# Macaron block on eight cores: the second bias is spread behind five tiles of layer one, tile zero is made in two column halves, filler matmuls become single, the output leaves in four stores

## What was changed

The orders of all five engines are rewritten. `spread_b2` stands behind `up 0 0-4`; `up 0 0` waits for the first unit of 256 tokens, multiplies those columns, and waits for the second unit only before the other half. `warm` is one identity matmul and no longer two; 45 of them and 8 `rewarm` stand in the order, where 22 and 4 stood. `rewarm 2-3` moves behind `up 2 2`, `up 2 3-4` ahead of `project 2-3`, and `rewarm 4-7` behind the last `down`. On DVE `norm 3` stands ahead of `up 0 3`. Each of four 128-token tiles is stored by itself as soon as it is ready, where two stores took two tiles each. The lists of the attention's steps (cut below) are interleaved anew as well, with no step left out.

```diff
--- before.py
+++ after.py
@@ -110,56 +110,57 @@
 ORDER_TEXT = {
     "pe": """
-    warm 0-1, transpose 0-1, warm 2, spread_b2, warm 3-4, up 0 0-5, transpose 2-3, up 0 6, down 0 0 0, up 0 7,
-    up 1 0-2, down 0 0 1, down 0 1 0-1, down 0 2 0-1, down 0 3 0-1, up 1 3-5, transpose 4-5, up 1 6-7, qkv 0 0-3,
-    down 1 0 0-1, down 1 1 0-1, down 1 2 0-1, down 1 3 0-1, values 0 0-1, warm 5-6, transpose 6-7, warm 7-9,
-    maxima 0 0-1, qkv 1 0-1, warm 10-11, values 1 0, qkv 1 2, values 1 1, maxima 0 2-3, warm 12-13, maxima 0 4-5,
-    qkv 1 3, warm 14-16, maxima 1 0, max_rows 0, maxima 1 1, warm 17-18, maxima 1 2-4, warm 19-20, maxima 1 5,
-    maxima 2 0-1, scores 0, maxima 2 2, scores 1, maxima 2 3-4, warm 21, maxima 2 5, maxima 3 0, sums 0, max_rows 1,
...
-    scores 40-41, project 0-1, scores 42-43, sums 40-42, scores 44-45, sums 43, transpose 8, scores 46-47,
-    sums 44-47, up 2 0, select, rewarm 0-3, up 2 1-2, project 2-3, up 2 3-7, down 2 0 0-1, transpose 9,
-    down 2 1 0-1, up 3 0-7, down 3 0 0-1, down 3 1 0-1
+    warm 0-2, transpose 0, warm 3-4, transpose 1, warm 5-8, up 0 0-4, spread_b2, up 0 5, transpose 2-3, up 0 6-7,
+    down 0 0 0, up 1 0-1, down 0 0 1, down 0 1 0-1, down 0 2 0-1, down 0 3 0-1, up 1 2-5, transpose 4-5, up 1 6-7,
+    qkv 0 0-3, down 1 0 0-1, down 1 1 0-1, down 1 2 0-1, down 1 3 0-1, values 0 0-1, warm 9-11, transpose 6-7,
+    warm 12-16, maxima 0 0-1, qkv 1 0-1, warm 17, values 1 0, qkv 1 2, maxima 0 2-3, warm 18-28, maxima 0 4-5,
+    qkv 1 3, values 1 1, warm 29, max_rows 0, maxima 1 0-1, warm 30-34, maxima 1 2-4, warm 35-38, maxima 1 5,
+    maxima 2 0-1, scores 0, maxima 2 2, scores 1, maxima 2 3, warm 39-40, maxima 2 4-5, warm 41-43, maxima 3 0-1,
...
+    sums 42-43, scores 46, transpose 8, scores 47, sums 44-47, up 2 0, select, rewarm 0-1, up 2 1-2, rewarm 2-3,
+    up 2 3-4, project 2-3, up 2 5-7, down 2 0 0-1, transpose 9, down 2 1 0-1, up 3 0-7, down 3 0 0-1, down 3 1 0-1,
+    rewarm 4-7
     """,
     "dve": """
-    stats 0-1, norm 0-1, split_w1 0, transpose 0-1, split_w1 1-2, stats 2, split_w1 3, stats 3, up 0 1-2, norm 2,
-    up 0 3, norm 3, transpose 2, up 0 4, transpose 3, up 0 5-7, down 0 1 1, stats 4, down 0 3 1, stats 5, up 1 1-2,
-    norm 4-5, up 1 3-4, transpose 4-5, up 1 5-7, qkv 0 0-3, down 1 1 1, stats 6, down 1 3 1, stats 7, norm 6-7,
...
-    maxima 4 0-13, maxima 5 0-13, maxima 6 0-13, maxima 7 0-8, attention 0 0, maxima 7 9-13, attention 0 1,
-    attention 1 0, project 0-1, stats 8, norm 8, transpose 8, low_rows, tail 0-1, up 2 1, project 2-3, up 2 2,
-    stats 9, up 2 3-7, norm 9, transpose 9, down 2 0 1, down 2 1 1, up 3 1-7, down 3 0 1, down 3 1 1
+    stats 0-1, norm 0-1, split_w1 0, transpose 0-1, split_w1 1-3, stats 2-3, up 0 1-2, norm 2-3, up 0 3,
+    transpose 2-3, up 0 4-7, down 0 1 1, down 0 3 1, up 1 1, stats 4-5, up 1 2, norm 4-5, up 1 3-4, transpose 4-5,
+    up 1 5-7, qkv 0 0-3, down 1 1 1, stats 6, down 1 3 1, stats 7, norm 6-7, transpose 6-7, maxima 0 0-1, qkv 1 0-2,
...
+    maxima 7 0-13, attention 0 0-1, attention 1 0, project 0-1, stats 8, norm 8, transpose 8, low_rows, tail 0-1,
+    up 2 1-2, project 2-3, up 2 3-4, stats 9, up 2 5-7, norm 9, down 2 0 1, transpose 9, down 2 1 1, up 3 1-7,
+    down 3 0 1, down 3 1 1
     """,
     "act": """
-    split_w1 0, transpose 0-1, spread_b2, split_w1 1-3, up 0 0-3, weight 4, up 0 4, transpose 2, weight 5,
-    transpose 3, up 0 5, weight 6, up 0 6-7, weight 7-8, up 1 0-4, transpose 4-5, up 1 5-7, qkv 0 0, parts 0 0,
...
+    split_w1 0, transpose 0-1, split_w1 1-3, up 0 0-3, weight 4, spread_b2, up 0 4, weight 5, transpose 2-3, up 0 5,
+    weight 6, up 0 6-7, weight 7-8, up 1 0-4, transpose 4-5, up 1 5-7, qkv 0 0, parts 0 0, qkv 0 1-2, parts 0 1-2,
...
     """,
     "pool": """
-    constants, norm 0-3, weight 4-8, mask_rows, base 0-1, norm 4-5, base 2, parts 0 0-3, base 3, norm 6-7,
-    parts 1 0-1, split_max 0, parts 1 2-3, split_max 1, own_rows 0-1, split_max 2-5, picks, split_max 6-7,
-    attention 0 0-1, norm 8, base 8, norm 9, base 9
+    constants, norm 0-3, weight 4-8, mask_rows, base 0-3, norm 4-5, parts 0 0-3, norm 6-7, parts 1 0-2, split_max 0,
+    parts 1 3, split_max 1, own_rows 0, picks, own_rows 1, split_max 2-7, attention 0 0-1, norm 8, base 8, norm 9,
+    base 9
     """,
     "sp": """
     keep 0 0 0-2, keep 0 1 0-2, keep 0 2 0-2, keep 0 3 0-2, load_keys 0 0, load_queries 0 0-1, load_keys 0 1-3,
-    keep 1 0 0-2, keep 1 1 0-1, load_queries 0 2, keep 1 1 2, keep 1 2 0-2, keep 1 3 0-2, load_queries 0 3,
-    load_keys 1 0, load_queries 1 0, sums 3, load_queries 1 1, load_keys 1 1, sums 7, load_keys 1 2,
-    load_queries 1 2, sums 11, load_queries 1 3, load_keys 1 3, sums 15, sums 23, gather 0-3, sums 31, gather 4-5,
-    sums 39, gather 6, store 0-1
+    keep 1 0 0-2, keep 1 1 0-2, load_queries 0 2, keep 1 2 0-2, keep 1 3 0-2, load_queries 0 3, load_keys 1 0,
+    load_queries 1 0, sums 3, load_queries 1 1, load_keys 1 1, sums 7, gather 0, load_keys 1 2, sums 11,
+    load_queries 1 2-3, load_keys 1 3, sums 15, sums 23, gather 1-2, sums 31, gather 3-5, sums 39, gather 6,
+    store 0-3
     """,
 }
 
@@ -440,8 +441,8 @@
                     sp.dma_start(dst[rows, c, grp // 2, :], src).then_inc(o_loaded[KT * c + grp // 2], 16)
 
             def store(c):
-                sp.wait_ge(out_ready, 2 * c + 2)
-                sp.dma_start(out_v[:, 2 * c:2 * c + 2], x2[:, 2 * c:2 * c + 2]).then_inc(out_stored, 16)
+                sp.wait_ge(out_ready, c + 1)
+                sp.dma_start(out_v[:, c], x2[:, c]).then_inc(out_stored, 16)
 
             def load_x(e):
                 sp.dma_start(x1[:, 2 * e:2 * e + 2], x_v[:, 2 * e:2 * e + 2]).then_inc(x_loaded[e], 16)
@@ -464,7 +465,7 @@
             for name, *which in ORDER["sp"]:
                 if name in does:
                     does[name](*which)
-            sp.wait_ge(out_stored, 16 * 2)
+            sp.wait_ge(out_stored, 16 * OT)
 
         @block.gpsimd
         def _(pool):
@@ -879,12 +880,17 @@
                 if f == 0 and m % (MT // W1) == 0:
                     pe.wait_ge(w1_lo, m // (MT // W1) + 1)
                 if m == 0:
-                    pe.wait_ge(xt_lo, (2, 4, 9, 10)[f])
+                    pe.wait_ge(xt_lo, (1, 4, 9, 10)[f])
                 bank_free("up", f, m)
                 t, cols = (f, slice(0, CH)) if f < 2 else (0, ffn_cols(f))
-                for k in range(KT):
-                    last = mm3(hid_ps(f, m), lambda p: w1[:, p, k, P * m:P * (m + 1)], lambda p: xt[t][:, p, k, cols],
-                               k == 0, k == KT - 1)
+                pieces = [slice(0, QH), slice(QH, CH)] if (f, m) == (0, 0) else [cols]
+                for n, piece in enumerate(pieces):
+                    if n:
+                        pe.wait_ge(xt_lo, 2)
+                    out = hid_ps(f, m)[:, piece] if len(pieces) > 1 else hid_ps(f, m)
+                    for k in range(KT):
+                        last = mm3(out, lambda p: w1[:, p, k, P * m:P * (m + 1)], lambda p: xt[t][:, p, k, piece],
+                                   k == 0, k == KT - 1)
                 last.then_inc(hid_done, 1)
 
             def spread_b2():
@@ -1031,8 +1037,7 @@
 
             def warm(_):
 
-                for n in range(2):
-                    nc.tensor.matmul(pv_ps[:, n, 0:P], ident[:], ident[:], start=True, stop=True)
+                nc.tensor.matmul(pv_ps[:, 0, 0:P], ident[:], ident[:], start=True, stop=True)
 
             does = dict(transpose=transpose, spread_b2=spread_b2, up=up, down=down, qkv=qkv, values=values, maxima=maxima, max_rows=max_rows, scores=scores,
                         sums=sums, select=select, project=project, warm=warm, rewarm=warm)
```

More of the change, by code:

```diff
@@ L128 @@
-    scores 34, maxima 7 13, scores 35, sums 32, scores 36-37, max_rows 7, sums 33-36, scores 38-39, sums 37-39,
-    scores 40-41, project 0-1, scores 42-43, sums 40-42, scores 44-45, sums 43, transpose 8, scores 46-47,
-    sums 44-47, up 2 0, select, rewarm 0-3, up 2 1-2, project 2-3, up 2 3-7, down 2 0 0-1, transpose 9,
-    down 2 1 0-1, up 3 0-7, down 3 0 0-1, down 3 1 0-1
+    warm 0-2, transpose 0, warm 3-4, transpose 1, warm 5-8, up 0 0-4, spread_b2, up 0 5, transpose 2-3, up 0 6-7,
+    down 0 0 0, up 1 0-1, down 0 0 1, down 0 1 0-1, down 0 2 0-1, down 0 3 0-1, up 1 2-5, transpose 4-5, up 1 6-7,
@@ new lines @@
+    qkv 0 0-3, down 1 0 0-1, down 1 1 0-1, down 1 2 0-1, down 1 3 0-1, values 0 0-1, warm 9-11, transpose 6-7,
+    warm 12-16, maxima 0 0-1, qkv 1 0-1, warm 17, values 1 0, qkv 1 2, maxima 0 2-3, warm 18-28, maxima 0 4-5,
+    qkv 1 3, values 1 1, warm 29, max_rows 0, maxima 1 0-1, warm 30-34, maxima 1 2-4, warm 35-38, maxima 1 5,
+    maxima 2 0-1, scores 0, maxima 2 2, scores 1, maxima 2 3, warm 39-40, maxima 2 4-5, warm 41-43, maxima 3 0-1,
+    scores 2, max_rows 1, scores 3, maxima 3 2-4, sums 0-3, max_rows 2, maxima 3 5, maxima 4 0-1, scores 4-5,
@@ new lines @@
```

(43 more changed lines are left out.)

## What the kernel has to compute

```python
x = x + 0.5 * ffn(layernorm(x))      # 256 -> 1024 -> 256, exact gelu, biases b1 and b2
x = x + attention(layernorm(x))      # 4 sequences of 1024 tokens, 16 heads, causal, half of each head rotated
x = x + 0.5 * ffn(layernorm(x))      # the same weights as the first
```

## The kernel as it stood

| | before |
|---|---|
| median of 3 runs | 185.11 us (184.77 to 199.38) |
| the profiled execution | 185.07 us |
| its span, slowest core | 183.3 us (cores 181.0 to 183.3) |
| PE busy | 172.5 us, 94% |
| DVE busy | 130.0 us, 71% |
| ACT busy | 98.2 us, 54% |
| POOL busy | 54.9 us, 30% |
| granted clock of the cores | 0.997 to 1.0 |
| the chain that ended last | PE 77%, DVE 7%, DMA 6%, ACT 2%, issue 2%, POOL 2% |

### Profiler output for the unedited kernel

How to read it: one execution, slowest core, us unless ns; L and a number is a source line. 1 busy time by engine, 2 the same in 40 slices (tenths; PEclk the granted TensorE clock), 3 DMA queues, 4 the chain that set the end, 5 groups by cost and what they waited for, 6 DMA issues and landing times.

```text
span 183.3 us, 4165 instructions; the slowest of 8 cores (181.0 to 183.3 us)
## 1 busy us (share of the span) xinstructions
PE 172.5 (94%) x1650; PEld 143.2 (78%) x1650; DVE 130.0 (71%) x243; ACT 98.2 (54%) x177; POOL 54.9 (30%) x106
## 2 busy tenths in 40 slices
PE   6989699999899999999969999999999999999993
PEld 6868588998699999987846776576665767999992
DVE  2487996038884857778969899888999438773440
ACT  3077887107854113251446665678667886481830
POOL 7504673895113450223451010201004350023000
PEclk9999999999999999999999999999999999999999
DMA  4999400096025767856652564201311010000101
GB/s 128 229 313 301 172 6 0 0 95 18 2 87 206 212 132 180 271 176 147 138 139 46 141 141 103 87 5 42 103 59 34 30 32 0 4 0 0 61 0 57
DMA packets 21453, 17.85 MB, mean 97 GB/s; under 512 B 2137, under 2 KB 20922, under 8 KB 21434
## 3 DMA queue, kind: packets, MB, share of 16 engines
q1 hardware_dynamic: 20130, 17.05, 33.6%
q0 software_dynamic: 1088, 0.49, 4.4%
q10 hardware_dynamic: 216, 0.05, 0.1%
HBM read 11.87 MB, written 6.16 MB: 98 GB/s over the span
## 4 chain that ended last, share of the span: by engine, by line
PE 77%; DVE 7%; DMA 6%; ACT 2%; issue 2%; POOL 2%; SPq 1%; ACTq 1%; POOLq 0%
PE ring L832 30%; PE bank L832 12%; PE ring L959 8%; PE pv_ps L1007 8%; PE bank L988 8%; PE pv_ps L1035 4%; DMA o_sb<-in_b 4%; DMA q_st<-q_pairs_d 3%; DVE xn L707 2%; PE bank L991 2%; DVE pmax L778 2%; PE ring L963 1%; ACTq L648 1%; PE ring L875 1%; PE bank L875 1%
## 5 line engine op out<-in xcount | busy, mean ns | idle before, releaser
L778 DVE TENSOR_REDUCE pmax<-ring 128x1 f32<-128x512 f32 (+1 forms) x56 | 35.1, 683 | 2.6 <-PE ring L959 1.5
L832 PE MATMUL ring<-xt,w 128*128 128x512 f32 (+1 forms) x192 | 35.4, 339 | 0.0
L832 PEld LDWEIGHTS ring<-xt,w 128*128 128x128 f32 x192 | 29.0, 188 | 4.0
L959 PE MATMUL ring<-k_st,q_st 104*128 104x512 bf16 (+1 forms) x96 | 27.7, 346 | 2.0 <-DMA q_st<-q_pairs_d 1.5
L657 ACT ACTIVATE behind_h<-bank 128x1024 f32<-128x1024 f32 (+3 forms) x32 | 25.0, 821 | 7.7 <-PE bank L991 5.6
L723 DVE TENSOR_TENSOR h<-g,h 128x512 fp32r<-128x512 f32 (+1 forms) x32 | 21.1, 678 | 7.8 <-ACT h L602 7.7
L988 PE MATMUL bank<-q_st,k_st 107*128 107x256 bf16 (+3 forms) x192 | 25.8, 246 | 0.5 <-ACT behind_xt L657 0.4
L832 PE MATMUL bank<-w,h 128*128 128x256 f32 x192 | 23.3, 280 | 0.0
L832 PEld LDWEIGHTS bank<-w,h 128*128 128x128 f32 x192 | 23.0, 188 | 0.3
L612 ACT ACTIVATE g<-ring,b_sb 128x512 f32<-128x512 f32 (+1 forms) x32 | 18.4, 578 | 8.4 <-PE ring L832 5.6
L988 PEld LDWEIGHTS bank<-q_st,k_st 107*128 107x128 bf16 x192 | 17.1, 98 | 6.4 <-ACT behind_h L657 1.2
(11 more groups left out here) (105 smaller groups left out, 260.1 us busy)
## 6 DMA issues: line engine op xcount, KB each, us to landing
k_st<-k_pairs_d SPq DMA_DIRECT2D x8, 384.0 KB, 5.8
k_pairs_d<-k_parts SPq DMA_DIRECT2D x4, 384.0 KB, 2.9
q_st<-q_pairs_d SPq DMA_DIRECT2D x8, 192.0 KB, 4.6
x<-in_x SPq DMA_DIRECT2D x4, 256.0 KB, 5.4
stage<-in_w1t SPq DMA_DIRECT2D x4, 256.0 KB, 7.3
stage<-in_w2t SPq DMA_DIRECT2D x2, 512.0 KB, 10.1
k_pairs_d<-k_parts SPq DMA_DIRECT2D x4, 256.0 KB, 2.8
o_d<-o_sb SPq DMA_DIRECT2D x7, 128.0 KB, 1.7
```

The lines of the kernel that those rows point to most:

```text
L778: nc.vector.tensor_reduce(pmax[:, grp, hs, i - 2, piece], src, axis=AX.X, op=ALU.max).then_inc(max_done, 1)
L832: done = nc.tensor.matmul(out, w(pw), acts(pa), start=first and n == 0, stop=last and n == len(PASSES) - 1)
L959: last = nc.tensor.matmul(dst, q_st[0:ROWS_S, c, GH * grp + hd, P * (i % 2):P * (i % 2 + 1)], k_st[0:ROWS_S, k0 // CH, GH * grp + hd, k0 % ...
```

## Timing with the edit

Faster: a run takes 1.6% less time than it did.

The kernel after takes 182.16 us (median), 0.984 of before, with a 95% interval of 0.9815 to 0.9866: 1.6% faster, about 3.0 us of the 185.11. The prediction of 183.7 us had just under half of that. In some executions the cores of one die ran at a lower clock throughout; the times here leave these out, and where an experiment had too few others, the spans of its cores at full clock (mean granted clock 0.996 or more) are compared instead.

A forecast was written before the change was run, and what follows sets the result against it. PE was taken to bound the kernel at both ends, busy 94% of the span with 77% of the chain of waits. Gains of 0.4 + 0.8 + 0.2 = 1.4 us turned 185.11 into 183.7 us, range 181.6 to 186.0.

The forecast's parts named there:

- The early start: Opening: matmuls start about 0.64 us earlier with the first token unit enough, less 0.2 us for halving the tile; net gain 0.4 us.
- the bias matmul's place: Opening: the moved bias matmul still runs and its wait ended before the token units did, so moving it alone gives little.
- The wait for the drawn-out normalization: Opening, later: PE's 1.61 us wait should mostly go with norm 3 one step earlier; counted as 0.8 us gained.
- The first reason: Opening: DVE drew two normalizations out to 2.90 us; norm 3 one step earlier should mostly remove PE's 1.61 us wait.
- What was given back: Opening: DVE's subtractions behind norm 3 meet GpSimd's weight work instead, so only 0.8 us was counted for the 1.61 us wait.
- The tail: Tail: the third tile's bank comes free only after DVE's second tail piece, at 157.83 us, where project starts already; gain 0.
- The stores: End: the last store takes 2.6 us for 256 KB; with half the bytes, 0.2 us off.
- The attention's new order: Attention: the new interleaving should give or cost some tenths; counted as 0.
- a risk of the new order: Attention: PE stands for DVE's maxima or key transfers, 0.6 us in each of eight stages, 188.5 us; slower by over 2%, chance 0.06.

## Afterwards

### Why the prediction was wrong

The main cause of the measured 3.0 us is that PE stands less: in the opening, and in the first half of the attention, which the prediction put at zero. With the opening alone the spans of the cores fell by 1.9 us (+- 0.4); with the new order of the first half of the attention alone, from the values of the first chunk to the fourth stage of the maxima, the kernel took 183.51 us against 184.71. To this, four stores bring the end 0.5 us nearer. The three together on the kernel before took 181.2 us, no more than the 182.16 us of the whole change, so nothing else in the change is needed for its gain.

**The early start, forecast at 0.4 us: right in kind, too small.** The sum was 0.64 us earlier less 0.2 us for halving the tile, with the bias matmul worth nothing. Halving cost less, 0 to 0.1 us: in after the second tile started 1.46 to 1.58 us after the first, in before 1.49. The 0.14 us for a matmul of 256 columns came from a row whose time includes the end of its last matmul; such matmuls start 0.12 us apart. The bias matmul, moved out of a wait, cost 0.7 us later on. But this was paid ahead of a wait of 1.61 us, and that shrank to 0.81. With the new start alone (halves and bias matmul) nothing was lost to the values: 53.72 us after the first tile, against 53.85. So the term is 0.64 + 0.13 = 0.8 us in the slowest core. On the mean of the cores the first tile began at 10.37 us and not 11.35, and the spans fell by 1.1 us (+- 0.4), though such differences also come from the landings. That the bias matmul's place gives little held for the slowest core, where tile zero began 0.19 us after its tokens were ready; on six others it had begun 0.40 to 0.56 us after them, with the bias matmul and fillers in front.

**The wait for the drawn-out normalization, forecast at 0.8 us: the wait as forecast, the size in part by luck.** With only the new orders behind the start, the stretch to the values was 0.81 us shorter. The first reason held. In before, the second normalization of unit 3 took 2.58 us where others take 0.41, and ended at 22.34 us, with GpSimd's subtraction of a weight, 19.82 + 2.37 = 22.19 us. One step earlier, all four take 1.38 us, and PE's 1.61 us are gone. The Trainium skill, page "SBUF — State Buffer", section "SBUF: two separate sides", calls the ports that VectorE and GpSimd share an exclusive lock, where the loser blocks for the whole instruction; by that rule, the trace agrees in that DVE's instruction ended only 0.15 us behind GpSimd's, but by the records DVE's had started first, 0.05 us ahead, too close to say which had the ports. What was given back is there as well: a wait of 0.84 us for DVE at 30.10 us in after. But about 0.45 us of the 0.81 is a gain that was not forecast, a wait of 0.55 us that shrank to 0.10: `up 1 2` moved behind the last `down` gives four tiles, 5.6 us, to cover the normalization of the first units of the attention, where three had covered 4.2 us of its 5.2. The step that was forecast is worth the rest, 0.4 us.

**The tail, forecast at 0: right for its reason.** PE stands 1.02 us where the filler had stood, until the bank that DVE's second tail piece reads is free. The later part as a whole, with the end of the attention, is 0.4 us longer on the mean, from project 0 to the last result, and no run says which of its moves costs that.

**The stores, forecast at 0.2 us: too small.** 128 KB landed in 1.7 us and 256 KB in 2.2, and the end came 0.5 us nearer. A row for 128 KB, 1.7 us, was on the page of before, for the stores of the attention's output. The four stores were only run together with the other parts.

**The step that failed: "The attention's new order should give or cost some tenths: 0."** The new order of the first half of the attention was worth 1.2 us by itself. Before, the slowest core stood 1.52 us ahead of stage 3 of the maxima, for a load of queries. That load is issued in SP's order behind the last query parts of the second chunk, and these pass through PE, DVE, ACT and GpSimd. Two things had to change, and did not help one by one. With five filler matmuls fewer and nothing else, PE arrived earlier and stood for the load, and the spans fell by 0.3 us (+- 0.35). With the query parts, and so the load, 0.9 us earlier and the filler left in its places, the wait for the load went, from 0.77 us on the mean to none, but PE stood for DVE's maxima instead, and the stretch became 0.2 us shorter. With the whole new order it is 1.2 us shorter, 1.1 of it ahead of stage 3. The filler is not less in after, 53 single matmuls for 26 pairs, and 35 for 34 up to stage 3; eleven of them stand in one place where PE would have waited for DVE. That this placement is what the other two runs lacked is read from their traces; it was not moved by itself. The wait for the load was in the profile, and the prediction named transfers in the attention, those of the keys, only as a risk of the new order, not as time to be won.

**The metric is the slowest core.** This the prediction left out. The wait for the load differs by core, 0 to 1.5 us before, and with it the spans. With the new order of the first half of the attention alone the mean span fell by 0.8 us and the time of the slowest core by 1.2.

### What to carry to other kernels

Read the waits of the bottleneck on every core, not on one, and ask of each what its transfer is queued behind: where two chains meet, a change to one of them gives little until the other moves too, and a test of one alone misleads. Put filler matmuls in places where the engine would stand, never ahead of something that another engine waits for. Work that moves out of a wait costs its full time, but if it stands ahead of another wait, that one pays for it.

### What the runs showed of the hardware

A short wait of PE can cost more than itself. With the new opening alone a core stood 1.71 us for queries and then had a granted clock of 0.5 for about 3.4 us, and it ended at 182.9 us, the others at 178.6 to 180.6; with the load of queries alone brought earlier, two cores stood 1.10 and 1.50 us for the second bias and fell as well, and on one of them 36 matmuls took 10.19 us instead of 8.64. It does not follow each time: before, core 6 stood 1.52 us for queries with no fall, and in after, core 3 stood 1.71 us ahead of its first tile and stayed at 1.00. The Trainium skill, page "TensorE: Matmul & The Clock Gate", section "HAM oscillation — how this bites in real kernels", tells of a matmul kernel whose waits for transfers let the clock fall again and again; by that rule, the two traces with a fall agree in kind, but the waits told of there are longer than the 1.10 to 1.71 us measured here, and here the measurement decides. In the profiled executions of before, of the new start alone and of the earlier load alone, PE's wait for these queries or the bias reached 1.1 us or more on some core; in after neither wait is left (it is gone with the new order of the attention's first half alone, too). In its ten executions no core of after had a mean clock of 0.988 to 0.991, as such a fall leaves; before had seven such cores, with spans of 183.6 to 185.2 us, in 32 executions, so this may be a part of the gain in the slowest core, but it is argued from mean clocks and not from rows. That the wait for the bias alone is worth a part of the gain was not tried by itself: moving the bias matmul was only run together with the halves.

The start of the first tile differs by core and execution, between 9.6 and 12.6 us in the profiled executions, and with eight cores the latest counts. Three things hold it up. The first quarter of the weights was copied as early as 5.4 us and as late as 9.9. The second bias held PE for up to 1.50 us with the old start. And the filler at the very start does not always take the same time: its 28 records took 4.79 us on core 0 of after and 6.31 us on core 1, where the profile gives a granted clock of 1.00 for both from 3 us on; why stays open.
